# Causal attention in one large kernel: the row sums of the exponentials move from TensorE to GpSimd for the steps off the diagonal

## The chip, the cores and the metric

The kernel runs on one NeuronCore of a Trainium2 chip, as one launch. The metric is the time on the device in microseconds (us). Five engines run side by side: TensorE (PE, matrix products; its weight loads are listed as PEld), VectorE (DVE), ScalarE (ACT), GpSimd (POOL) and the queue of DMAs (SP). They wait for each other through semaphores.

## The reference, cut to what matters

A graph network layer is followed by a transformer block. Here only the attention of the block matters. Its input has T = 3327 rows of 128 channels, there are 4 heads of 32 channels, and 2 heads of keys and values.

```
q = q * cos + _rotate_half(q) * sin
k = k * cos + _rotate_half(k) * sin
k = jnp.repeat(k, NREP, axis=1)
v = jnp.repeat(v, NREP, axis=1)
scores = jnp.einsum('bhtd,bhsd->bhts', q, k) / jnp.sqrt(jnp.float32(HD))
causal = jnp.tril(jnp.ones((Tx, Tx), dtype=bool))
scores = jnp.where(causal[None, None], scores, jnp.float32(-1e+30))
att = jax.nn.softmax(scores, axis=-1)
y = jnp.einsum('bhts,bhsd->bhtd', att, v).transpose(0, 2, 1, 3).reshape(Bx, Tx, Cx)
x = x + y @ wo.T
```

The softmax needs, for each query, the sum of its exponentials over all keys. How this sum is formed is what the change touches.

## The kernel before, in words

The sequence is cut into 26 blocks of 128 rows. Queries are taken in seven chunks, `QCH`: chunks 0 to 5 hold four blocks (512 queries), chunk 6 holds two (256). For a chunk c the loop runs over steps, one block of 128 keys each. A step off the diagonal, a full step, has all the chunk's queries and no mask; there are 4c of them. A diagonal step i covers the queries from block i on (512, 384, 256, 128 columns) and has a mask on its first block. `attention_plan` lists the steps, in all 110: in each chunk the diagonal steps first and then the full ones.

One step n does this, on three engines:

- `scores(n)` on TensorE: keys times queries into `S` (four heads side by side in four banks of PSUM, L1447), then a product that subtracts each query's maximum (`NR`, L1453), and on diagonal steps the mask (L1457). `S` has one buffer, so `scores(n)` waits until the exponentials of step n-1 are done (`s_e`).
- the exponential on ScalarE (L1507), from `S` into `pt`, which has two buffers, taken in turn. One instruction covers the four heads, 2048 elements in each partition when the step is full. It waits until step n-2 has been used up (`s_pv`).
- `values(n)` (L1469): `pt` times V, added up in `O`; and `sums(n)` (L1476): `pt` times a matrix of ones, added up in `D`. Both are four products, one for each head, in separate columns of the array. Their results stay in PSUM over the whole chunk.

The maximum that is subtracted has to be known before the chunk starts, so a second stream of work runs beside this one: for the next chunk the scores are computed once more in bf16 into one of two banks of `M` (L1422, with L1425 for the mask), and VectorE takes the maximum of each product (`max` tasks, L1539). A bank is written again only when the VectorE instruction that read it is done (`s_mr`). The `max` tasks of chunk c+1, 16 x (c+2) of them (56 for the last, narrower chunk), are spread evenly over slots in chunk c: three groups for each step, on all steps but the last. TensorE issues them by hand-written order: `scores(n)`, group 0, `values(n-1)`, group 1, `sums(n-1)`, group 2. After the last `max` task, `shifts` (L1520 to L1530) forms the negative maximum, and a `row` task (L1430, L1544) puts it into `NR`; it sits in the last step of the chunk.

When a chunk is complete, `divide` on VectorE takes the reciprocal of `D` (L1560) and multiplies `O` by it (L1562). `values` of the next chunk's first step waits for that, since `O` and `D` have one buffer each. In VectorE's order `divide` stands ahead of group 2 of the next chunk's first step. A `proj` task (L1436, L1549, L1553) then applies the output weights and adds the result to the rows `XL`.

GpSimd does one memset (L1405) in this stage and no DMA of its own there.

Of the kernel before, what the change touches and what calls it, by code (L numbers as in the profile page):

```python
# [5 lines left out]
P = 128  # L6
# [14 lines left out]
BANK = 512  # L21
# [12 lines left out]
AH, KV, HD = 4, 2, 32  # L34
# [13 lines left out]
ALU = mybir.AluOpType  # L48
ACT = mybir.ActivationFunctionType
# [1282 lines left out]
                pe.matmul(ps[:, base + 3, 0:w], wkp[:], h, start=True, stop=True).then_inc(s_mm, 1)  # L1332


def attention_plan():

    steps, tasks = [], []
    for c, (q0, nb) in enumerate(QCH):
        steps += [(c, q0 + i, i) for i in range(nb)] + [(c, kb, None) for kb in range(q0)]
    tasks = [[[], [], []] for _ in steps]
    first = [next(n for n, s in enumerate(steps) if s[0] == c) for c in range(len(QCH))] + [len(steps)]
    for c in range(len(QCH) - 1):
        nb = QCH[c + 1][1]
        todo = [("max", c + 1, h, s, kc) for kc in range(c + 2) for h in range(AH) for s in range(nb)]
        slots = [(n, g) for n in range(first[c], first[c + 1] - 1) for g in range(3)]
        for k, task in enumerate(todo):  # L1350
            n, g = slots[k * len(slots) // len(todo)]
            tasks[n][g].append(task)
        tasks[first[c + 1] - 1][1].append(("row", c + 1))
        tasks[first[c + 1] + 1][2].append(("proj", c))
    opening = [("max", 0, h, s, 0) for h in range(AH) for s in range(QCH[0][1])] + [("row", 0)]
    closing = [("proj", len(QCH) - 1)]
    number = {}
    for task in opening + [x for groups in tasks for group in groups for x in group] + closing:
        number[task] = len(number)
    return steps, first, tasks, opening, closing, number  # L1360


def attention_program(nc, t, T):
# [9 lines left out]
    Q32, K32, QA, KA, V, XL = (T[k] for k in ("Q32", "K32", "QA", "KA", "V", "XL"))  # L1373
    REP = AH // KV
    steps, first, tasks, opening, closing, number = attention_plan()
    width = [nb * P for _, nb in QCH]

    with ExitStack() as ctx:
        sem = lambda name: ctx.enter_context(nc.semaphore("t_" + name))
        tile = lambda name, shape, dt=F32: ctx.enter_context(nc.sbuf_tensor("t_" + name, shape, dt))  # L1380
# [1 line left out]
        O = ctx.enter_context(nc.psum_tensor("t_O", [P, BANK], F32))  # L1382
        D = ctx.enter_context(nc.psum_tensor("t_D", [P, BANK], F32))
        M = ctx.enter_context(nc.psum_tensor("t_M", [P, 2, BANK], F32))
        pt = tile("pt", [P, 2, AH, BANK])
        os_, rec, wo = tile("os", [P, BANK]), tile("rec", [P, BANK]), tile("wo", [P, C])
        sq = tile("sq", [P, 4, C])
        pm = tile("pm", [P, len(QCH), AH, 4])
        mx, rest = tile("mx", [P, AH, 4]), tile("rest", [P, AH, 4])
        nm = tile("nm", [P, 2, 4, AH, HD], BF16)  # L1390
        NR, two = tile("NR", [P, 2, BANK], BF16), T["two"]
        s_in, s_zero, s_s, s_e, s_pv, s_os, s_rec, s_m, s_mr, s_dve, s_nm, s_sq = map(
            sem, ("in", "zero", "s", "e", "pv", "os", "rec", "m", "mr", "dve", "nm", "sq"))
        block = ctx.enter_context(nc.Block())

        @block.sync
# [6 lines left out]
        @block.gpsimd  # L1403
        def _(g):
            g.memset(nm[:], 0.0).then_inc(s_zero, 1)  # L1405
            g.wait_ge(s_zero, 1)

        @block.tensor
        def _(pe):
            def task(what):  # L1410
                j = number[what]
                bank = M[:, j % 2, :]
                if j >= 2:
                    pe.wait_ge(s_mr, j - 1)
                if what[0] == "max":
                    _, c, h, s, kc = what
                    if (h, s, kc) == (0, 0, 0) and c * BANK in GROUPS[1:3]:
                        pe.wait_ge(T["s_stack"][GROUPS.index(c * BANK)], 16 * STACK_DMAS)
                    masked = kc == c
                    w = (s + 1) * P if masked else BANK  # L1420
                    q = (QCH[c][0] + s) * P
                    m = pe.matmul(bank[:, 0:w], QA[0:STACK, h, q:q + P], KA[0:STACK, h // REP, kc * BANK:kc * BANK + w],  # L1422
                                  start=True, stop=not masked)
                    if masked:
                        m = pe.matmul(bank[:, s * P:w], T["eyeb"][:], T["cmask"][:], start=False, stop=True)  # L1425
                elif what[0] == "row":
                    c = what[1]
                    pe.wait_ge(s_nm, c + 1)
                    for s in range(QCH[c][1]):
                        m = pe.matmul(bank[:, s * P:(s + 1) * P], nm[:, c % 2, s, :, :].rearrange("p h d -> p (h d)"),  # L1430
                                      T["eyeb"][:], start=True, stop=True)
                else:
                    c = what[1]
                    pe.wait_ge(s_os, c + 1)
                    for s in range(QCH[c][1]):
                        m = pe.matmul(bank[:, s * P:(s + 1) * P], os_[:, s * P:(s + 1) * P], wo[:],  # L1436
                                      start=True, stop=True)
                m.then_inc(s_m, 1)

            def scores(n):  # L1440
                c, kb, i = steps[n]
                q0, col, w = QCH[c][0] * P, 0 if i is None else i * P, width[c]
                if n:
                    pe.wait_ge(s_e, n)
                for h in range(AH):
                    r = slice(HD * h, HD * (h + 1))
                    pe.matmul(S[:, h, col:w], K32[r, kb * P:(kb + 1) * P], Q32[r, q0 + col:q0 + w],  # L1447
                              start=True, stop=False, tile_position=(HD * h, 0))
                if n == first[c]:
                    pe.wait_ge(s_mr, number["row", c] + 1)  # L1450
                for h in range(AH):
                    r = slice(HD * h, HD * (h + 1))
                    m = pe.matmul(S[:, h, col:w], two[r, :], NR[r, c % 2, col:w],  # L1453
                                  start=False, stop=i is None, tile_position=(HD * h, 0))
                if i is not None:
                    for h in range(AH):
                        m = pe.matmul(S[:, h, col:col + P], T["eyeb"][:], T["cmaskT"][:], start=False, stop=True)  # L1457
                m.then_inc(s_s, 1)

            def values(n):  # L1460
                c, kb, i = steps[n]
                col, w = 0 if i is None else i * P, width[c]
                pe.wait_ge(s_e, n + 1)
                if c and n == first[c]:
                    pe.wait_ge(s_os, c)
                for h in range(AH):
                    r = slice(HD * h, HD * (h + 1))
                    g = HD * (h // REP)
                    pe.matmul(O[r, col:w], V[:, kb, g:g + HD], pt[:, n % 2, h, col:w],  # L1469
                              start=n == first[c], stop=False, skip_group_check=True, tile_position=(0, HD * h))  # L1470

            def sums(n):
                c, kb, i = steps[n]
                col, w = 0 if i is None else i * P, width[c]
                for h in range(AH):
                    m = pe.matmul(D[HD * h:HD * (h + 1), col:w], T["ones"][:, 0:HD], pt[:, n % 2, h, col:w],  # L1476
                                  start=n == first[c], stop=False, skip_group_check=True, tile_position=(0, HD * h))
                m.then_inc(s_pv, 1)

            pe.wait_ge(s_in, 16)  # L1480
            for what in opening:
                task(what)
            for n in range(len(steps)):
                scores(n)
                for what in tasks[n][0]:
                    task(what)
                if n:
                    values(n - 1)
                for what in tasks[n][1]:
                    task(what)  # L1490
                if n:
                    sums(n - 1)
                for what in tasks[n][2]:
                    task(what)
            values(len(steps) - 1)
            sums(len(steps) - 1)
            for what in closing:
                task(what)

        @block.scalar  # L1500
        def _(a):
            for n, (c, kb, i) in enumerate(steps):
                col, w = 0 if i is None else i * P, width[c]
                a.wait_ge(s_s, n + 1)
                if n >= 2:
                    a.wait_ge(s_pv, n - 1)
                a.activation(pt[:, n % 2, :, col:w], S[:, :, col:w], ACT.Exp,  # L1507
                             scale=float(HD) ** -0.5).then_inc(s_e, 1)

        @block.vector  # L1510
# [593 lines left out]
```

## Time and profile before

| | |
|---|---|
| time, median of 3 runs | 1748.87 us (1748.08 to 1749.73) |
| profiled execution: its own time, its span | 1752.13 us, 1750.2 us |
| TensorE busy | 1463.8 us, 84% of the span |
| VectorE busy | 1069.4 us, 61% |
| ScalarE busy | 652.0 us, 37% |
| GpSimd busy | 102.3 us, 6% |
| the attention stage | about 979 to 1472 us of the span |

The span runs from the first to the last instruction of the execution. A timeline row gives the start, the duration, the engine, the line, the operation, the output and its inputs, the shape, how many instructions were merged into the row, and in brackets how long the engine idled before it and who ended that. Durations of TensorE's products overlap each other, since they are pipelined, so that the time from one start to the next says more than the duration of one.

### The profile page before, as it was taken

How to read it: one execution, taken by the hardware profiler on the slowest of the kernel's cores; microseconds unless marked ns; L12 is line 12 of the kernel's file. 1: busy time of each engine (PE TensorE's matmuls, PEld its weight loads, DVE VectorE, ACT ScalarE, POOL GpSimd, SP SyncE). 2: the span in 40 equal slices, each digit the busy share in tenths (PEclk: the TensorE clock that was granted, in tenths of full speed). 3: DMA queues.
4: the chain of work that ended last, by engine and by line, in shares of the span. 5: the costliest groups of instructions: out<-in, count | busy, mean ns of one | idle time of the engine just before them, and what ended most of it. 6: DMA issues, size and time to landing. Idle time of an engine off the chain costs nothing. (4 is left out here: it accounts for less than half of the span.)

```text
span 1750.2 us, 19547 instructions
## 1 busy us (share of the span) xinstructions
PE 1463.8 (84%) x7830; PEld 698.1 (40%) x7830; DVE 1069.4 (61%) x1428; ACT 652.0 (37%) x582; POOL 102.3 (6%) x109
## 2 busy tenths in 40 slices
PE   3898978699999999995947578989999988059991
PEld 3443348244444444442424122222222235047770
DVE  4555543688888888880766776676765312724462
ACT  3000000577676777671523112323343444013330
POOL 0000000000000000000000000000000000560154
PEclk9899988799999999997978699999999998579995
DMA  3476720322223232202023300000000002122222
GB/s 132 170 250 191 242 79 9 153 100 95 105 90 111 85 116 80 78 1 60 0 75 126 82 1 1 1 1 1 1 1 1 1 1 94 35 84 60 64 79 80
DMA packets 55981, 128.45 MB, mean 73 GB/s; under 512 B 6757, under 2 KB 40333, under 8 KB 52173
## 3 DMA queue, kind: packets, MB, share of 16 engines
q1 hardware_dynamic: 52557, 120.31, 20.8%
q0 software_dynamic: 3328, 6.82, 1.4%
q8 instruction: 65, 1.06, 0.3%
q14 instruction: 31, 0.25, 0.0%
HBM read 109.51 MB, written 13.76 MB: 70 GB/s over the span
## 5 line engine op out<-in xcount | busy, mean ns | idle before, releaser
L633 PE MATMUL m_G<-room,m_hw 128*128 128x512 f32 (+1 forms) x1092 | 442.1, 564 | 6.3 <-DVE room L575 6.3
L1539 DVE TENSOR_REDUCE t_pm<-t_M 128x1 f32<-128x512 f32 (+3 forms) x392 | 233.4, 631 | 139.6 <-PE t_M L1422 96.1
L633 PEld LDWEIGHTS m_G<-room,m_hw 128*128 128x128 f32 x1092 | 208.3, 191 | 242.0 <-issue 225.5
L1507 ACT ACTIVATE t_pt<-t_S 128x2048 f32<-128x2048 f32 (+1 forms) x110 | 168.5, 1532 | 318.6 <-PE t_S L1453 188.6
L300 PE MATMUL a_ps<-a_at,H 128*128 128x512 f32 (+1 forms) x364 | 164.3, 594 | 10.9 <-DVE a_mm L250 10.9
L1422 PE MATMUL t_M<-KA,QA 96*128 96x512 bf16 (+3 forms) x392 | 133.3, 381 | 39.1 <-DVE t_pm L1539 23.5
L575 DVE TENSOR_TENSOR room<-room 128x3328 f32<-128x3328 f32 x42 | 150.8, 3619 | 8.2 <-ACT room L603 5.5
L569 DVE TENSOR_SCALAR room<-NM,Ecol 128x3328 f32<-128x3328 f32 x52 | 101.6, 1953 | 65.5 <-PE m_G L633 63.7
L1422 PEld LDWEIGHTS t_M<-KA,QA 96*128 96x128 bf16 x392 | 34.9, 98 | 208.2 <-DVE t_pm L1539 168.7
L1447 PE MATMUL t_S<-Q,K 32*128 32x512 f32 (+3 forms) x880 | 108.7, 564 | 3.2 <-ACT t_pt L1507 0.6
L1469 PE MATMUL t_O<-t_pt,V 128*32 128x512 f32 (+3 forms) x880 | 102.6, 539 | 6.0 <-DVE t_os L1562 5.9
L605 ACT ACTIVATE room<-room 128x3328 f32<-128x3328 f32 x26 | 77.4, 2977 | 80.6 <-DVE room L569 80.6
L300 PEld LDWEIGHTS a_ps<-a_at,H 128*128 128x128 f32 x364 | 67.6, 197 | 96.9 <-issue 81.0
L1476 PE MATMUL t_D<-t_pt,ones 128*32 128x512 f32 (+3 forms) x880 | 101.4, 534 | 0.0
L1782 DVE TENSOR_TENSOR e_hh<-e_sg,e_ps 128x341 f32<-128x341 f32 x66 | 33.7, 511 | 99.7 <-ACT e_sg L1822 99.7
L1880 PE MATMUL e_ps<-e_w,e_xT 128*128 x264 | 92.2, 473 | 2.4 <-ACT e_xT L1816 0.9
L608 ACT ACTIVATE room<-NM,EcolN 128x3328 f32<-128x3328 f32 x26 | 80.0, 3077 | 14.9 <-PE m_G L633 14.8
L603 ACT ACTIVATE room<-room 128x3328 f32<-128x3328 f32 x26 | 77.4, 2977 | 20.5 <-DVE room L569 20.5
L1742 POOL DMA_INDIRECT xtable<-e_r,e_slot x52 | 51.7, 995 | 539.9 <-DVE e_slot L1647 524.4
L293 ACT COPY NS<-a_ps 128x1792 f32<-128x1792 f32 (+1 forms) x2 | 3.1, 1546 | 204.8 <-PEq L353 204.8
L247 DVE TENSOR_SCALAR room<-a_at 128x1792 fp8e4<-128x1792 f32 (+1 forms) x52 | 53.4, 1026 | 40.9 <-DMA a_at<-in_adjT 40.0
L611 ACT ACTIVATE room<-room 128x3328 f32<-128x3328 f32 x26 | 77.4, 2978 | 0.8
(264 smaller groups left out, 1657.1 us busy)
## 6 DMA issues: line engine op xcount, KB each, us to landing
a_at<-in_adjT SPq DMA_DIRECT2D x26, 896.0 KB, 4.6
room<-in_adjT SPq DMA_DIRECT2D x14, 1664.0 KB, 6.9
a_at<-in_adjT SPq DMA_DIRECT2D x26, 768.0 KB, 4.3
XR<-in_adjT SPq DMA_DIRECT2D x6, 1664.0 KB, 7.0
H<-in_adjT SPq DMA_DIRECT2D x6, 1664.0 KB, 6.8
e_xt<-xtable SPq DMA_DIRECT2D x15, 256.0 KB, 3.1
ytable<-e_y SPq DMA_DIRECT2D x15, 256.0 KB, 2.4
q_cs<-in_rope SPq DMA_DIRECT2D x1, 3328.0 KB, 11.2
```

What stands on the lines that cost most here:

```text
L300: m = pe.matmul(ps[:, a:a + w], H[:, b.row, :], at[:, b.slot, a:a + w], start=b.start, stop=False, skip_group_check=True)
L569: v.tensor_scalar(ys[n % NY], NM[:, h, :], Ecol[:, b * EROWS + h:b * EROWS + h + 1], 0.0, ALU.add, ALU.min).then_inc(s_z, 1)
L575: v.tensor_tensor(ys[n % NY], ys[n % NY], slots[b % NA], ALU.mult).then_inc(s_w, 1)
L608: a.activation(ys[(n + 2) % NY], NM[:, 2, :], ACT.Relu, scale=-1.0, bias=EcolN[:, b * EROWS + 2:b * EROWS + 3]).then_inc(s_relu, 1)
L633: m = pe.matmul(G[:, k, 0:w], hw[:, b % 2, h * C:(h + 1) * C], ys[n % NY][:, c0:c0 + w], start=(n == 0), stop=(n == HEADS * NB - 1), skip_ ...
L1422: m = pe.matmul(bank[:, 0:w], QA[0:STACK, h, q:q + P], KA[0:STACK, h // REP, kc * BANK:kc * BANK + w], start=True, stop=not masked)
L1447: pe.matmul(S[:, h, col:w], K32[r, kb * P:(kb + 1) * P], Q32[r, q0 + col:q0 + w], start=True, stop=False, tile_position=(HD * h, 0))
L1469: pe.matmul(O[r, col:w], V[:, kb, g:g + HD], pt[:, n % 2, h, col:w], start=n == first[c], stop=False, skip_group_check=True, tile_position ...
L1476: m = pe.matmul(D[HD * h:HD * (h + 1), col:w], T["ones"][:, 0:HD], pt[:, n % 2, h, col:w], start=n == first[c], stop=False, skip_group_che ...
L1507: a.activation(pt[:, n % 2, :, col:w], S[:, :, col:w], ACT.Exp, scale=float(HD) ** -0.5).then_inc(s_e, 1)
L1539: v.tensor_reduce(pm[:, kc, h, s:s + 1], bank[:, 0:w], AX, ALU.max).then_inc(s_mr, 1)
L1880: m = pe.matmul(ps[:, 1 + i + 2 * (n % 2), 0:HID], xT[:, g % 2, at:at + P], w[:, ds(e, 1), :].rearrange("p a c -> p (a c)"), start=True, s ...
```

## The change

Three things change in `attention_plan` and `attention_program`.

1. In chunks 1 to 5 the full steps no longer have a `sums` product. GpSimd adds their exponentials element by element into one tile `acc` of 128 x 4 x 512 fp32: the first add of a chunk takes the first two full steps, each further one takes `acc` and one more step, which makes 4c-1 adds in chunk c and 55 in all. After the last diagonal step's `sums` TensorE waits for the last add and multiplies `acc` by the ones once, four products, into `D`.
2. The diagonal steps of every chunk come after its full steps. The slots for `max` tasks now leave out the last two steps of a chunk, not the last one.
3. `pt` has three buffers. The exponential of step n waits for the use of step n-3 by TensorE, and where that step is added up on GpSimd, for its add too.

Chunk 0 has no full step, and chunk 6 keeps its `sums` in every step.

```diff
-        steps += [(c, q0 + i, i) for i in range(nb)] + [(c, kb, None) for kb in range(q0)]
+        steps += [(c, kb, None) for kb in range(q0)] + [(c, q0 + i, i) for i in range(nb)]
...
-        slots = [(n, g) for n in range(first[c], first[c + 1] - 1) for g in range(3)]
+        slots = [(n, g) for n in range(first[c], first[c + 1] - 2) for g in range(3)]
...
+    pooled = [c in POOLED and i is None for c, kb, i in steps]
+    adds, freed = [], {}
+    for c in POOLED:
+        ns = [n for n in range(first[c], first[c + 1]) if pooled[n]]
+        adds += [(c, ns[0], ns[1])] + [(c, None, n) for n in ns[2:]]
...
-        pt = tile("pt", [P, 2, AH, BANK])
+        pt, acc = tile("pt", [P, PT, AH, BANK]), tile("acc", [P, AH, BANK])
...
+            for k, (c, n0, n1) in enumerate(adds):
+                if n0 is not None and k:
+                    g.wait_ge(s_pv, first[c])
+                if k:
+                    g.wait_ge(s_add, k)
+                g.wait_ge(s_e, n1 + 1)
+                one = acc[:] if n0 is None else pt[:, n0 % PT, :, :]
+                g.tensor_tensor(acc[:], one, pt[:, n1 % PT, :, :], ALU.add).then_inc(s_add, 1)
...
             def sums(n):
                 c, kb, i = steps[n]
-                col, w = 0 if i is None else i * P, width[c]
-                for h in range(AH):
-                    m = pe.matmul(D[HD * h:HD * (h + 1), col:w], T["ones"][:, 0:HD], pt[:, n % 2, h, col:w],
-                                  start=n == first[c], stop=False, skip_group_check=True, tile_position=(0, HD * h))
+                if pooled[n]:
+                    return
+                opens = all(pooled[x] for x in range(first[c], n))
+                m = total(pt[:, n % PT, :, :], 0 if i is None else i * P, width[c], opens)
+                if c in POOLED and n + 1 == first[c + 1]:
+                    pe.wait_ge(s_add, last_add[c])
+                    m = total(acc, 0, width[c], False)
                 m.then_inc(s_pv, 1)
...
-                if n >= 2:
-                    a.wait_ge(s_pv, n - 1)
+                if n >= PT:
+                    a.wait_ge(s_pv, n - PT + 1)
+                    if pooled[n - PT]:
+                        a.wait_ge(s_add, freed[n - PT])
```

(`total(source, col, w, opens)` is the four products with ones that stood in `sums`; `PT` is 3, `POOLED` is chunks 1 to 5.)

## Rows read from the trace of the kernel before

**Rows 1.** The page's first part: busy time, share and instructions by engine.
```profile
PE 1463.8 (84%) x7830; PEld 698.1 (40%) x7830; DVE 1069.4 (61%) x1428; ACT 652.0 (37%) x582; POOL 102.3 (6%) x109
```

**Rows 2.** Windows from reciprocal to reciprocal; length; PE, PEld, DVE, ACT, POOL; clock, DMA.
```profile
1025.43:1072.38 46.95, 40.22 (x315) 12.67 (x315) 33.59 (x64) 12.46 (x8) 0.00 (x0) 0.96 0.00 1
1072.38:1136.00 63.62, 59.00 (x446) 17.16 (x445) 45.03 (x82) 19.97 (x12) 0.00 (x0) 0.95 0.00 1
1136.00:1217.16 81.16, 76.60 (x573) 21.85 (x571) 55.38 (x96) 27.48 (x16) 0.00 (x0) 0.96 0.00 1
1217.16:1313.96 96.80, 92.63 (x699) 24.80 (x698) 65.04 (x111) 34.98 (x20) 0.00 (x0) 0.98 0.00 1
1313.96:1410.79 96.83, 94.13 (x764) 25.47 (x767) 41.28 (x70) 41.64 (x24) 0.00 (x0) 0.98 0.00 1
1410.79:1467.26 56.47, 49.89 (x728) 23.93 (x728) 5.67 (x11) 25.17 (x25) 0.00 (x0) 0.94 0.01 2
```

**Rows 3.** The timeline of TensorE, one full step of chunk 4.
```profile
1264.24 1.14 PE L1447 MATMUL t_S<-Q,K 32*128 32x512 f32 x8
1265.21 0.39 PE L1453 MATMUL t_S<-t_NR,two 32*128 32x512 bf16 x4
1265.53 0.61 PE L1422 MATMUL t_M<-KA,QA 96*128 96x512 bf16 x2
1266.07 1.07 PE L1469 MATMUL t_O<-t_pt,V 128*32 128x512 f32 x8
1267.07 0.39 PE L1422 MATMUL t_M<-KA,QA 96*128 96x512 bf16 x1
1267.39 1.06 PE L1476 MATMUL t_D<-t_pt,ones 128*32 128x512 f32 x8
1268.39 0.60 PE L1422 MATMUL t_M<-KA,QA 96*128 96x512 bf16 x2
1268.92 1.14 PE L1447 MATMUL t_S<-Q,K 32*128 32x512 f32 x8
```

**Rows 4.** The timeline of ScalarE, exponentials of chunk 5.
```profile
1324.37 1.02 ACT L1507 ACTIVATE t_pt<-t_S 128x1024 f32<-128x1024 f32 x1 [7.32 <-PE t_S L1457]
...
1330.45 1.88 ACT L1507 ACTIVATE t_pt<-t_S 128x2048 f32<-128x2048 f32 x1 [2.23 <-PE t_S L1453]
1333.78 1.88 ACT L1507 ACTIVATE t_pt<-t_S 128x2048 f32<-128x2048 f32 x1 [1.45 <-PE t_S L1453]
...
1405.62 1.88 ACT L1507 ACTIVATE t_pt<-t_S 128x2048 f32<-128x2048 f32 x1 [1.89 <-PE t_S L1453]
```

**Rows 5.** Timelines of TensorE and VectorE, maxima in a run (chunks 0 and 1).
```profile
997.16 0.39 PE L1422 MATMUL t_M<-KA,QA 96*128 96x512 bf16 x1 [0.21 <-DVE t_pm L1539]
...
1021.96 0.60 PE L1422 MATMUL t_M<-KA,QA 96*128 96x512 bf16 x2
1023.12 0.39 PE L1422 MATMUL t_M<-KA,QA 96*128 96x512 bf16 x1 [0.57 <-DVE t_pm L1539]
...
1022.37 3.14 DVE L1539 TENSOR_REDUCE t_pm<-t_M 128x1 f32<-128x512 f32 x5 [1.71 <-PE t_M L1422]
```

**Rows 6.** GpSimd's group in this stage; VectorE's timeline, adds behind the attention.
```profile
L1405 POOL MEMSET t_nm<- 128x1024 bf16 x1 | 1.0, 951 | 977.2 <-POOLq L1225 977.2
...
1473.83 2.50 DVE L96 TENSOR_TENSOR e_r<-XL,e_inv 128x512 f32<-128x512 f32 x4
```

**Rows 7.** Timelines of VectorE and TensorE, from chunk 3 to chunk 4.
```profile
1217.16 3.36 DVE L1560 RECIPROCAL t_rec<-t_D 128x512 f32<-128x512 f32 x1
...
1222.22 1.42 PE L1469 MATMUL t_O<-t_pt,V 128*32 128x512 f32 x8
...
1224.54 1.87 PE L1476 MATMUL t_D<-t_pt,ones 128*32 128x512 f32 x8
1226.34 1.16 PE L1436 MATMUL t_M<-t_wo,t_os 128*128 128x128 f32 x8
...
1228.60 0.71 PE L1447 MATMUL t_S<-Q,K 32*128 32x256 f32 x8
```

More of the change, by code:

```diff
@@ L1332, in _ @@
                 pe.matmul(ps[:, base + 3, 0:w], wkp[:], h, start=True, stop=True).then_inc(s_mm, 1)
+PT = 3
+POOLED = range(1, 6)
 def attention_plan():
@@ L1376, in attention_program @@
     width = [nb * P for _, nb in QCH]
+    pooled = [c in POOLED and i is None for c, kb, i in steps]
[4 more added lines that the diff above has]
+    for k, (c, n0, n1) in enumerate(adds):
+        freed.update({n: k + 1 for n in (n0, n1) if n is not None})
+    last_add = {c: max(k + 1 for k, add in enumerate(adds) if add[0] == c) for c in POOLED}
     with ExitStack() as ctx:
@@ L1391, in attention_program @@
         NR, two = tile("NR", [P, 2, BANK], BF16), T["two"]
-        s_in, s_zero, s_s, s_e, s_pv, s_os, s_rec, s_m, s_mr, s_dve, s_nm, s_sq = map(
-            sem, ("in", "zero", "s", "e", "pv", "os", "rec", "m", "mr", "dve", "nm", "sq"))
+        s_add, s_in, s_zero, s_s, s_e, s_pv, s_os, s_rec, s_m, s_mr, s_dve, s_nm, s_sq = map(
+            sem, ("add", "in", "zero", "s", "e", "pv", "os", "rec", "m", "mr", "dve", "nm", "sq"))
         block = ctx.enter_context(nc.Block())
@@ L1406, in _ @@
             g.wait_ge(s_zero, 1)
+            for k, (c, n0, n1) in enumerate(adds):
+                if n0 is not None and k:
[5 more added lines that the diff above has]
+                g.tensor_tensor(acc[:], one, pt[:, n1 % PT, :, :], ALU.add).then_inc(s_add, 1)
         @block.tensor
@@ L1468, in values, with total @@
                     g = HD * (h // REP)
-                    pe.matmul(O[r, col:w], V[:, kb, g:g + HD], pt[:, n % 2, h, col:w],
-                              start=n == first[c], stop=False, skip_group_check=True, tile_position=(0, HD * h))
+                    m = pe.matmul(O[r, col:w], V[:, kb, g:g + HD], pt[:, n % PT, h, col:w],
+                                  start=n == first[c], stop=False, skip_group_check=True, tile_position=(0, HD * h))
+                if pooled[n]:
+                    m.then_inc(s_pv, 1)
+            def total(source, col, w, opens):
+                for h in range(AH):
+                    m = pe.matmul(D[HD * h:HD * (h + 1), col:w], T["ones"][:, 0:HD], source[:, h, col:w],
+                                  start=opens, stop=False, skip_group_check=True, tile_position=(0, HD * h))
+                return m
             def sums(n):
                 c, kb, i = steps[n]
-                col, w = 0 if i is None else i * P, width[c]
-                for h in range(AH):
-                    m = pe.matmul(D[HD * h:HD * (h + 1), col:w], T["ones"][:, 0:HD], pt[:, n % 2, h, col:w],
-                                  start=n == first[c], stop=False, skip_group_check=True, tile_position=(0, HD * h))
+                if pooled[n]:
+                    return
[4 more added lines that the diff above has]
+                    m = total(acc, 0, width[c], False)
                 m.then_inc(s_pv, 1)
@@ L1504, in _ @@
                 a.wait_ge(s_s, n + 1)
-                if n >= 2:
-                    a.wait_ge(s_pv, n - 1)
-                a.activation(pt[:, n % 2, :, col:w], S[:, :, col:w], ACT.Exp,
+                if n >= PT:
+                    a.wait_ge(s_pv, n - PT + 1)
+                    if pooled[n - PT]:
+                        a.wait_ge(s_add, freed[n - PT])
+                a.activation(pt[:, n % PT, :, col:w], S[:, :, col:w], ACT.Exp,
                              scale=float(HD) ** -0.5).then_inc(s_e, 1)
```

## The prediction, made before the changed kernel ran

> **What bounds the kernel now.** I read the page's busy shares first [rows 1]: TensorE is busy 84% of the span, VectorE 61%, GpSimd 6%. An average over many stages says little about one, so the second view is the windows from one chunk's reciprocal to the next [rows 2]. There TensorE is busy 40.2 of 47.0 us in chunk 1, 76.6 of 81.2 in chunk 3, 94.1 of 96.8 in chunk 5. VectorE follows it in the early chunks (33.6 of 47.0) and falls back in chunk 5 (41.3 of 96.8). So TensorE sets the pace, and work taken off it should count. The third view, TensorE's timeline over one full step of chunk 4 [rows 3], shows how. From 1264.24 to 1268.92 is 4.68 us, with no idle time: 1.29 for the scores, 0.54 for a pair of maxima, 1.00 for `values`, 0.32 for one maximum, 1.00 for `sums`, 0.54 for a pair. The reader should see also what is interleaved: maxima come two by two, with a product of 1.00 between them.
>
> **What the removed products are worth, alone.** A full step of chunk c in 1 to 5 loses 1.00 us of TensorE; chunk c has 4c of them. The one behind the divide cost more, 1226.34 - 1224.54 = 1.80, since TensorE had stood idle before it and ran at the lower of its two clocks (1.87 in rows 7 against 1.06 in rows 3). The total over `acc` adds 1.00 back for each chunk. Chunk c so gives 4c + 0.8 - 1.0: 3.8, 7.8, 11.8, 15.8 and 19.8 us, together 59.
>
> **What the maxima take back.** `M` has two banks, and without `sums` groups 1 and 2 form one run. What a run costs stands in [rows 5]: two products at 1021.96, the third only at 1023.12, 1.16 later, after 0.57 of waiting for VectorE; from then on one product every 0.60 (0.39 and 0.21 of idle; VectorE's five reductions take 3.14, 0.63 each). A run of three costs 1.16 + 0.32 = 1.48, a run of four 2.08. Apart, with `sums` between, they cost 0.54 + 0.32 = 0.86 and 1.08. So 0.62 or 1.00 of the 1.00 saved comes back. The `sums` product was cover for the reductions.
>
> How often each happens follows from the plan. Chunk 4 issues 96 maxima in 18 x 3 = 54 slots, which repeats as (2,2,2), (2,1,2), (2,2,1): 1.00 comes back once, 0.62 twice, mean 0.75. I charge this to 4c - 2 steps of a chunk (one lies in the divide's stall, one beside narrow diagonal steps). Chunk 4: -15.8 + 14 x 0.75 = -5.3. Chunk 3 has 80 maxima in 42 slots, nearly all pairs, mean 0.89: -11.8 + 10 x 0.89 = -2.9. Chunk 2 has 64 in 30 slots, four of them with three maxima: some 1.03 for each of 6 steps, -1.6. Chunk 1 has 48 in 18 slots, mostly three: a slot of three waits by itself, and 3.3 of its 3.8 come back, -0.5 (it can't do better than -3.8; I allow +1). In chunk 5 only 56 maxima lie in 66 slots, so a run has at most two and nothing comes back.
>
> **The adds.** No instruction of the trace adds on GpSimd. Its nearest row is the memset [rows 6], 0.951 us for 1024 elements of 2 bytes. By elements one stream of 2048 takes 1.9 us, by bytes 3.8. An add reads two streams and writes one. The lower end is 1.9, if all run together; 3.8 is two streams by elements, 5.7 three, and the upper end, two streams by bytes, 7.6. VectorE's adds [rows 6] take 2.50 for four of 512 elements. GpSimd's row is the nearer one, and I see no reason why streams should overlap fully or not at all; I take 4.6 with its semaphores, near the middle of 3.8 and 5.7.
>
> The Trainium skill prices this very operation (GPSIMD Engine Reference, section 3, Performance versus the Vector engine): 4497 ns for an fp32 add of 2048 elements against 2293 ns on VectorE, and it advises against elementwise work there. By its 4.5 the sum below would be some 2 us lower. VectorE's 2.50 here fits it; for GpSimd no row does yet.
>
> Where does 4.6 bind? A full step takes an exponential, and step n's waits for the add of n-3. In chunks 1 to 4 the new steps last 4.3 to 4.9 (chunk 4: (4.91 + 4.31 + 4.31)/3 = 4.5), so the adds fall behind by 0.1 a step at most, which three buffers and the diagonal steps absorb. In chunk 5 the steps took (1405.62 - 1333.78)/18 = 3.99 [rows 4]. Without `sums` TensorE needs 2.99, the chain scores, exponential, scores allows 3.33 (1333.78 - 1330.45), and the adds 4.6: **GpSimd becomes the bound there.** Count from the reciprocal at 1313.96. The third step's exponential began at 1324.37, +10.4; it comes 1.8 earlier and, full width, ends at about +11.0 (0.5 more of scores, 1.88 of exponential). The second add starts then, and 18 adds of 4.6 end at 93.8. Behind the last: exponential of 256 columns 1.0 (row 1324.37), the last diagonal score 0.6, `values`, row and `sums` at 256 columns 1.5, the next scores 0.7, the last `values` and `sums` 0.7, the total 1.0, together some 6. That is 99.8 against 96.8, **+3.0**, where TensorE alone would have given -12.
>
> **What is moved.** The diagonal steps' products are the same in another place. The divide's stall stays: the reciprocal's 3.36 [rows 7] begins behind the total as it did behind the last `sums`, and `values` waits for the same product with `O`. The total's wait for the last add costs nothing as long as four diagonal steps (some 11 us) lie between. The memset of GpSimd is done before. SP's queue and the DMAs are not passed by anything. In chunk 0, 32 maxima go into 6 slots, not 9; VectorE paces them either way, and the last two steps now run behind them: -2 to +3, I take +1. The last two steps of a chunk have no maxima as cover, but `shifts` and the row still find two steps of 2 us. The end of chunk 6 is narrower by half a `values` and a `sums`, -0.5.
>
> **The sum.** +1 - 0.5 - 1.6 - 2.9 - 5.3 + 3.0 - 0.5 = -6.8 us. The profiled execution took 1752.1, span 1750.2; the median of the runs is 1748.9, 3.3 lower. The difference is made inside the span and applies to both: 1742 us. A change within 0.2% (3.5 us) could not be told from none.
>
> **The rivals.**
> - *The maxima take nothing back* (VectorE keeps up, the pairs spread). For it: VectorE is busy only 65 of 96.8 us in chunk 4 [rows 2]. Against: rows 5 show the wait itself. Chunks 1 to 3 would give 3.8, 7.8, 11.8, and chunk 4, then bound by adds (12.8 + 14 x 4.6 + 6 = 83.2), 13.6: -33.5, 1715 us.
> - *The add is cheap*, 3.8 or less. Chunk 5: 11.0 + 18 x 3.8 + 6 = 85.4, that is -11.4; total -21.2, 1728 us. Below 3.3 nothing more comes, since the exponentials bind.
> - *The add is dear: slower than before.* Each 0.1 us on it costs chunk 5 1.8; from 5.0 us on it decides, at which the sum is zero. At 5.7 chunk 5 adds 19.8 and chunk 4 ends at 12.8 + 14 x 5.7 + 6 = 98.6, 7.1 worse: +20, 1769 us. At 7.6 chunks 2 and 3 are bound as well, and it is some +100.
> - *TensorE's clock falls in chunk 5*, where it would idle 1.6 of each 4.6 us. After idling near the divide it ran at the lower level (1.87 for 1.06, rows 7). At that level its 3.0 of a step become some 5.5, 0.9 above the add; over all 20 steps +18, 1760 us. Against: pauses of 1.6, not the 3 to 5 of the divide.
> - *GpSimd and VectorE block each other.* VectorE's few instructions with two inputs in SBUF (L1528, L1553) could wait for a running add, 4.6 at most each. `shifts` has 3 to 4 us of cover, and L1553 comes when GpSimd waits for the third step's exponential. I price it at 0 to 8 us, 1746 us. The Trainium skill has such a lock (SBUF - State Buffer, Who interferes with whom) for instructions with two SBUF inputs, and none for reductions out of PSUM; no row here shows it.
> - *The change does nothing measurable*: 1749 us.
>
> **Chances.** My forecast 0.44 (its own range 1734 to 1749), no give-back 0.12, cheap add 0.16, dear add 0.14, clock 0.07, blocking 0.04, no effect 0.03. Of the 0.44 about 0.32 lies below -0.2% and 0.11 within. With the two fast rivals (0.28) that makes faster 0.60; within 0.2%: 0.11 + 0.03 + 0.02 of the blocking and 0.02 of a dear add near 5.0: 0.18; slower 0.22. The range runs from 1720 to 1764: it leaves out most of the no-give-back case (0.08) and adds above 5.5 us (0.10).
>
> **What the new profile should show.** L1476 with 880 - 240 + 20 = 660 products. 55 adds on GpSimd, about 4.5 us each. In chunk 4 runs of three and four maxima with waits of 0.2 to 0.6 for VectorE, steps of 4.3 and 4.9. In chunk 5 exponentials 4.6 apart that wait for the add, window near 100 us; in chunks 1 to 4 near 46, 62, 78 and 91. The window of chunk 6 about the same. I am wrong if the add's duration is off by more than 0.4, if chunk 4's steps fall under 4.2, or if products in chunk 5 last twice as long as in chunk 4.

## The result, and the profile after

The changed kernel takes 1744.87 us (median of 20 runs, 1743.49 to 1746.61), the kernel before 1748.41 (20 runs beside them, 1746.24 to 1751.51). The ratio is 0.998, with a 95% interval from 0.9974 to 0.9986: 3.5 us less, about half of the 6.8 that were forecast. The interval leaves out 1, but the change is about as small as the 0.2% that the prediction had named as the least that can be told from none. The profiled execution of the changed kernel took 1745.23 us, with a span of 1743.4. This span is 6.8 us shorter than the profiled one before, but that is no confirmation of the forecast: 3.5 us of it lie in the attention's windows below. The other 3.3 lie ahead of the first exponential (1.5) and behind the last reciprocal (1.8), where both kernels have the same work.

The page's first part after the change:

```profile
PE 1415.0 (81%) x7390; PEld 688.1 (39%) x7390; DVE 1069.6 (61%) x1428; ACT 651.9 (37%) x582; POOL 350.9 (20%) x164
```

TensorE has 440 entries fewer than the 7830 of [rows 1] and 48.8 us less of busy time (the trace counts each fp32 product of this stage as two, so these are 220 products). The time fell by 3.5. So some 45 us that TensorE does not work any more are waited for.

The windows between reciprocals, as in [rows 2], one row for each of chunks 1 to 6. (One bound in [rows 2] is off: the reciprocal of chunk 2 began at 1135.81, not at 1136.00, so that chunks 2 and 3 of the kernel before took 63.4 and 81.4 us, as in the table below.)

```profile
1025.03:1073.00 47.97, 37.70 (x292) 12.16 (x292) 33.64 (x64) 12.46 (x8) 13.51 (x3) 0.96 0.00 1
1073.00:1135.29 62.29, 51.37 (x388) 15.61 (x387) 43.74 (x79) 19.97 (x12) 31.56 (x7) 0.97 0.00 1
1135.29:1215.97 80.68, 69.38 (x485) 20.59 (x484) 54.67 (x96) 27.48 (x16) 49.70 (x11) 0.92 0.00 1
1215.97:1307.18 91.21, 78.42 (x579) 23.55 (x577) 63.70 (x110) 34.99 (x20) 67.77 (x15) 0.98 0.00 1
1307.18:1407.18 100.00, 78.50 (x612) 22.45 (x615) 44.10 (x70) 41.65 (x24) 85.89 (x19) 0.95 0.00 1
1407.18:1462.24 55.06, 48.86 (x732) 23.72 (x732) 5.67 (x11) 25.17 (x25) 0.00 (x0) 0.97 0.01 2
```

The reader should see two things. In chunk 4 TensorE is busy 78.4 of 91.2 us: 14.2 us of work went, and 5.6 us of time. In chunk 5 GpSimd is busy 85.9 of 100.0 us, and the window is longer than the 96.8 of before. The rows behind both follow: first TensorE's timeline over a full step of five maxima and one of six in chunk 4, against [rows 3].

```profile
1244.79 1.14 PE L1467 MATMUL t_S<-Q,K 32*128 32x512 f32 x8
1245.75 0.39 PE L1473 MATMUL t_S<-t_NR,two 32*128 32x512 bf16 x4
1246.08 0.61 PE L1442 MATMUL t_M<-KA,QA 96*128 96x512 bf16 x2
1246.62 1.06 PE L1489 MATMUL t_O<-t_pt,V 128*32 128x512 f32 x8
1247.61 0.63 PE L1442 MATMUL t_M<-KA,QA 96*128 96x512 bf16 x2
1248.79 0.39 PE L1442 MATMUL t_M<-KA,QA 96*128 96x512 bf16 x1 [0.55 <-DVE t_pm L1572]
1249.39 0.39 PE L1442 MATMUL t_M<-KA,QA 96*128 96x512 bf16 x1 [0.21 <-DVE t_pm L1572]
1249.71 1.14 PE L1467 MATMUL t_S<-Q,K 32*128 32x512 f32 x8
```

Where the sums product stood, TensorE waits 0.55 us for VectorE's reduction and 0.21 for the next. This step, of six maxima, takes 1249.71 - 1244.79 = 4.92. The one before it, of five, takes 1244.79 - 1240.47 = 4.32.

Second, the adds, from the page's costliest groups:

```profile
L1426 POOL TENSOR_TENSOR t_acc<-t_acc,t_pt 128x2048 f32<-128x2048 f32 x50 | 225.9, 4517 | 42.6 <-ACT t_pt L1540 39.7
```

And ScalarE's timeline in chunk 5, against [rows 4]:

```profile
1331.95 1.88 ACT L1540 ACTIVATE t_pt<-t_S 128x2048 f32<-128x2048 f32 x1 [1.45 <-PE t_S L1473]
1335.78 1.88 ACT L1540 ACTIVATE t_pt<-t_S 128x2048 f32<-128x2048 f32 x1 [1.95 <-POOL t_acc L1426]
1340.39 1.88 ACT L1540 ACTIVATE t_pt<-t_S 128x2048 f32<-128x2048 f32 x1 [2.73 <-POOL t_acc L1426]
1344.98 1.88 ACT L1540 ACTIVATE t_pt<-t_S 128x2048 f32<-128x2048 f32 x1 [2.72 <-POOL t_acc L1426]
```

The first exponentials of the chunk come 3.33 apart, as long as the three buffers are free. From 1335.78 on they wait for the adds, and they come 4.6 apart.

### The profile page after: what moved, and what is told of

Its sections match the earlier page's. It is cut to its first block and busy times, and to the rows that moved or that the text cites. A ratio compares the mean times of both kernels' runs of the same rounds, so it can differ in the third digit from the quotient of the medians.

```text
span 1743.4 us, 18777 instructions
## 1 busy us (share of the span) xinstructions
PE 1415.0 (81%) x7390; PEld 688.1 (39%) x7390; DVE 1069.6 (61%) x1428; ACT 651.9 (37%) x582; POOL 350.9 (20%) x164
## 5 line engine op out<-in xcount | busy, mean ns | idle before, releaser
L1572 DVE TENSOR_REDUCE t_pm<-t_M 128x1 f32<-128x512 f32 (+3 forms) x392 | 229.5, 630 | 133.5 <-PE t_M L1442 91.3
L1426 POOL TENSOR_TENSOR t_acc<-t_acc,t_pt 128x2048 f32<-128x2048 f32 x50 | 225.9, 4517 | 42.6 <-ACT t_pt L1540 39.7
L1442 PE MATMUL t_M<-KA,QA 96*128 96x512 bf16 (+3 forms) x392 | 135.5, 387 | 63.4 <-DVE t_pm L1572 48.8
L1467 PE MATMUL t_S<-Q,K 32*128 32x512 f32 (+3 forms) x880 | 110.8, 574 | 21.5 <-ACT t_pt L1540 18.5
```

The source lines that it names most:

```text
L1426: g.tensor_tensor(acc[:], one, pt[:, n1 % PT, :, :], ALU.add).then_inc(s_add, 1)
L1572: v.tensor_reduce(pm[:, kc, h, s:s + 1], bank[:, 0:w], AX, ALU.max).then_inc(s_mr, 1)
```

## The experiments

Eleven kernels were run. Ten build on the changed one; cheap_max_before has its edit in the kernel before. The table gives the windows of all of them, in us: from the first exponential to the first reciprocal for chunk 0, from reciprocal to reciprocal for the others. Each row of windows is one profiled execution. The last column is the ratio to the kernel before, timed on the same chip.

| kernel | c0 | c1 | c2 | c3 | c4 | c5 | c6 | ratio |
|---|---|---|---|---|---|---|---|---|
| before | 31.0 | 47.0 | 63.4 | 81.4 | 96.8 | 96.8 | 56.5 | 1 |
| changed | 32.2 | 48.0 | 62.3 | 80.7 | 91.2 | 100.0 | 55.1 | 0.998 |
| order_only | 32.2 | 49.5 | 64.2 | 80.3 | 95.9 | 96.3 | 55.3 | 1.0012 |
| no_chunk5 | 32.3 | 48.0 | 62.3 | 80.7 | 91.2 | 94.7 | 55.2 | 0.9952 |
| cheap_max | 27.8 | 47.3 | 56.8 | 71.1 | 83.7 | 100.0 | 56.4 | 0.9824 |
| cheap_max_before | 26.7 | 44.0 | 59.9 | 78.9 | 96.1 | 95.2 | 56.5 | 0.991 |
| half_add | 32.0 | 48.0 | 62.3 | 80.7 | 91.2 | 81.0 | 55.2 | 0.9868 |
| chunk5_3of4 | 32.1 | 48.0 | 62.3 | 80.7 | 91.2 | 84.5 | 55.1 | 0.9895 |
| leave_one | 30.8 | 48.7 | 63.5 | 77.3 | 92.5 | 99.8 | 56.3 | 0.9962 |
| two_buffers | 32.0 | 47.9 | 62.3 | 80.7 | 91.2 | 101.5 | 55.2 | 0.9993 |
| probe | 32.1 | 48.0 | 62.3 | 80.7 | 91.2 | 100.0 | 55.1 | not timed |
| spread | 32.1 | 49.3 | 62.2 | 79.3 | 90.7 | 92.9 | 56.1 | 0.994 |
| combined | 31.0 | 49.1 | 61.3 | 76.8 | 96.1 | 85.0 | 56.4 | 0.9907 |

### order_only: the order, the slots and the buffers without GpSimd

```diff
-POOLED = range(1, 6)
+POOLED = range(0)
```

> The changed kernel without its GpSimd part: every step has its product with ones again, the diagonal steps still stand last, the maxima still leave out two steps, three buffers of exponentials. My account (the change gains only by removed products, chunk 4 above all): 1749, within 2.5 us of the kernel before, chunk windows near 48, 63.5, 81.5, 97, 97, 55. Rival (the order and the buffers made the gain of 3.5 us): 1745, as the changed kernel.

Measured: 1750.28 us, ratio 1.0012 (1.0003 to 1.0021), 2 us slower than before. The rival is out. By the ratios the order, with slots that leave out two steps, costs 2.1 us (0.5 to 3.7), and GpSimd's part brings the changed kernel from 1.0012 to 0.998, 5.6 us. Chunk 1 is the dear one, 49.5 against 47.0, which I had not expected at that size: its 48 maxima now stand in 18 slots, most with three, and a slot of three waits by itself: in this window TensorE waits 8.1 us in all for VectorE's maxima, where it waited 6.0 before. The granted clock is not the reason, with 0.97 against 0.96.

### no_chunk5: chunk 5 keeps its sums on TensorE

```diff
-POOLED = range(1, 6)
+POOLED = range(1, 5)
```

> GpSimd adds in chunks 1 to 4 alone; chunk 5 has its product with ones in every step. My account (the adds bind chunk 5, 4.6 us a step against 4.0): window of chunk 5 back from 100.0 to about 97, in all 1741.5. Rival (the removed products of chunk 5 pay, and something else costs what is missing): slower than the changed kernel, up to 1755.

Measured: 1740.4 us, ratio 0.9952 (0.9938 to 0.9965). Chunk 5 takes 94.7 us instead of 100.0, the others are unchanged to 0.2. The adds in chunk 5 don't pay, they cost 5 us. That is 2 us more than the 3.0 I had charged, for without them chunk 5 is also shorter than the 96.8 of before, at a granted clock of 1.00 where [rows 2] have 0.98. Why the clock is better there was not tried.

### cheap_max and cheap_max_before: reductions at about half their length

```diff
-                    v.tensor_reduce(pm[:, kc, h, s:s + 1], bank[:, 0:w], AX, ALU.max).then_inc(s_mr, 1)
+                    v.tensor_reduce(pm[:, kc, h, s:s + 1], bank[:, 0:w // 2], AX, ALU.max).then_inc(s_mr, 1)
```

> The changed kernel with each maximum taken over the first half of its columns alone, so that VectorE's reductions take about half as long and part of each maximum is left out. My account (the removed products are given back because reductions lose their cover): chunks 1 to 4 come down to about 43, 55, 70 and 84 us, chunk 5 stays at 100 as the adds bind it; 1716 in all. Rival (TensorE waits in these chunks for exponentials, adds or its clock): chunks 1 to 4 stay within 2 us, 1745.

> The kernel before with the same half reductions. Its TensorE is busy in chunks 2 to 5 anyway: 1737, of it some 8 us in the opening and chunk 0 and 4 in chunk 1; chunks 3 to 5 stay within 2 us. So beside the changed kernel with the same cut the change would be worth some 20 us, not 3.5. Rival: both gain the same by the cut, and the change stays worth 3.5 us.

Measured: 1717.39 and 1732.47 us, ratios 0.9824 (0.9809 to 0.9839) and 0.991 (0.9895 to 0.9925). With short reductions the change is worth 15 us, not 3.5, though not the 20 that I had said. This is the sharpest test of the give-back, since TensorE's work is the same as in the changed kernel. Chunks 2, 3 and 4 fall to 56.8, 71.1 and 83.7 us, against 55, 70 and 84 foretold. Not all of this is waiting: in chunk 2 the clock is 0.97 with and without the cut, but in chunk 3 it is 0.98 instead of 0.92 and in chunk 4 1.00 instead of 0.98. TensorE's timeline of cheap_max in chunk 4:

```profile
1220.99 0.61 PE L1442 MATMUL t_M<-KA,QA 96*128 96x512 bf16 x2
1221.52 1.06 PE L1489 MATMUL t_O<-t_pt,V 128*32 128x512 f32 x8
1222.52 0.60 PE L1442 MATMUL t_M<-KA,QA 96*128 96x512 bf16 x2
1223.43 0.72 PE L1442 MATMUL t_M<-KA,QA 96*128 96x512 bf16 x2 [0.30 <-DVE t_pm L1572]
1224.08 1.14 PE L1467 MATMUL t_S<-Q,K 32*128 32x512 f32 x8
```

The run of four takes 1224.08 - 1222.52 = 1.56, where it took 1249.71 - 1247.61 = 2.10. I missed chunk 1: 47.3, not 43. Its window has a clock of 0.86, where the kernel before with the same cut has 0.96 and 44.0. So part of what the cut could give there went to the clock, and the kernel as a whole came out 1.4 us above my number. For cheap_max_before I was 4.5 us too high: VectorE's reductions held chunks 2 and 3 of the kernel before back too, by 3.5 and 2.5 us.

### half_add: an add of half the length

```diff
+            g.memset(acc[:], 1.0)
...
-                one = acc[:] if n0 is None else pt[:, n0 % PT, :, :]
-                g.tensor_tensor(acc[:], one, pt[:, n1 % PT, :, :], ALU.add).then_inc(s_add, 1)
+                one = acc[:, 0:2, :] if n0 is None else pt[:, n0 % PT, 0:2, :]
+                g.tensor_tensor(acc[:, 0:2, :], one, pt[:, n1 % PT, 0:2, :], ALU.add).then_inc(s_add, 1)
```

> The changed kernel with the adds of GpSimd over two of the four heads only, 1024 elements and some 2.3 us instead of 4.5; the sums of the other two heads are left out for the full steps. My account: chunks 1 to 4 stay within 1 us, since adds do not bind there, and chunk 5 falls from 100 to about 84, with exponentials 3.33 apart; 1729 in all. Rival (adds hold chunks 1 to 4 back as well, by their buffers or by VectorE): those chunks fall by 2 us or more each.

Measured: 1726.01 us, ratio 0.9868 (0.9853 to 0.9883). GpSimd's group in half_add:

```profile
L1427 POOL TENSOR_TENSOR t_acc<-t_acc,t_pt 128x1024 f32<-128x1024 f32 x50 | 117.3, 2346 | 128.0 <-ACT t_pt L1541 128.0
```

Chunks 1 to 4 stay where they were to 0.1 us, though each add now takes 2.35 us instead of 4.52. So adds bind nothing there, and the rival is out. Chunk 5 falls by 19 us to 81.0; I had said 84. Its exponentials come 3.33 apart all through:

```profile
1331.41 1.88 ACT L1541 ACTIVATE t_pt<-t_S 128x2048 f32<-128x2048 f32 x1 [1.45 <-PE t_S L1474]
1334.74 1.88 ACT L1541 ACTIVATE t_pt<-t_S 128x2048 f32<-128x2048 f32 x1 [1.45 <-PE t_S L1474]
```

### chunk5_3of4: as many adds as GpSimd can do in time

```diff
-    pooled = [c in POOLED and i is None for c, kb, i in steps]
+    pooled = [c in POOLED and i is None and (c < 5 or kb % 4 < 3) for c, kb, i in steps]
```

> The changed kernel, but in chunk 5 one full step in four keeps its product with ones on TensorE, so that 15 of 20 steps are added on GpSimd. My account: steps of 3.33, 3.33, 3.33 and 4.0 against three adds of 4.6 a round, 14.0 against 13.8: chunk 5 near 86, 1731 in all. Rival (with GpSimd this near its limit the adds still bind, or TensorE's clock falls): chunk 5 over 92.

Measured: 1730.26 us, ratio 0.9895 (0.988 to 0.991), 18 us under the kernel before and 14.6 under the changed one; chunk 5 at 84.5 us. This is the best kernel of the study that computes the whole reference. It is the same mechanism put to use: three adds of 4.6 just fit into a round of four steps. In the later rounds the exponentials come 3.33, 3.33, 3.33 and 4.24 apart, 14.2 us in all, and three adds take 13.8.

### two_buffers: without the third buffer

```diff
-PT = 3
+PT = 2
```

> The changed kernel with two buffers of exponentials instead of three. My account: an exponential waits for the add of the step before last; where adds do not bind there is room, and where they do the next add runs beside the exponential. Within 2 us of the changed kernel, 1745 to 1747. Rival (the third buffer is what hides GpSimd's 4.5 us): chunks 2 to 4 longer by a microsecond or more for each few steps, 1760 or more.

Measured: 1747.75 us, ratio 0.9993 (0.9983 to 1.0003). Chunks 0 to 4 do not change; chunk 5, where the adds bind, takes 1.5 us more. That is what the third buffer is worth by the windows; the ratios say 2.3 us, with intervals that overlap. The whole is 0.75 us above my range, and the rival with its 1760 is out: the third buffer is not what hides the adds in chunks 1 to 4.

### leave_one and combined: the slots

```diff
-        slots = [(n, g) for n in range(first[c], first[c + 1] - 2) for g in range(3)]
+        slots = [(n, g) for n in range(first[c], first[c + 1] - 1) for g in range(3)]
```

> The changed kernel with the maxima spread over all steps of a chunk but the last, as in the kernel before, not over all but the last two. My account (fewer slots with three maxima in chunk 1, fewer runs of four in the others): chunk 1 1.5 us shorter, chunks 2 to 4 within 1.5, 1743 in all. Rival (the row of maxima comes too late for the next chunk's first scores): every chunk about 1 us longer, 1750.

> The kernel chunk5_3of4 with the maxima spread over all steps of a chunk but the last, as in leave_one. If the 2.8 us by which leave_one beat the changed kernel belong to its slots, 1727.5. Rival (they were TensorE's clock in chunk 3, 77.3 against 80.7 us, with chunks 1 and 2 longer, and fall another way each time the program shifts): between 1728 and 1732, with single chunk windows off by 1 to 3 us in both directions, and the clock of the window with them.

leave_one took 1742.08 us, ratio 0.9962 (0.9949 to 0.9976), which looks like a gain of 3 us. The windows don't show where from. Its profiled execution was the slowest of its five, 1745.61 us, no faster than the changed kernel's, and its seven windows add up to 469.0 us against 469.4. Within them nothing went as I had expected: chunk 1 is longer (48.7), chunks 2 and 4 too, and chunk 3 shorter by 3.3 us at a clock of 0.96 instead of 0.92. combined has the same edit beside chunk5_3of4, and takes 1731.53, ratio 0.9907 (0.9891 to 0.9924), not better than chunk5_3of4 alone. There the low clock sits in chunks 1 (0.86) and 4 (0.93, 96.1 us against 91.2). The windows of combined for chunks 3 and 4:

```profile
1133.85:1210.66 76.81, 65.16 (x485) 20.00 (x484) 54.66 (x97) 27.48 (x16) 49.70 (x11) 0.98 0.00 1
1210.66:1306.80 96.14, 82.61 (x579) 23.88 (x577) 64.04 (x110) 34.99 (x20) 67.72 (x15) 0.93 0.00 1
```

The rival of the second expectation holds: the low stretches move from chunk to chunk. They do so even where the work is the same. combined differs from leave_one in chunk 5 alone, and yet chunk 2 takes 61.3 us against 63.5, at clocks of 0.97 and 0.92, and chunk 4 takes 96.1 against 92.5, at 0.93 and 0.98. In chunk 2 TensorE waits 2.98 us behind the divide and runs `values` at the lower clock (1.94) in both kernels; then combined has its next scores at the higher clock and leave_one still at the lower one:

```profile
1083.92 1.14 PE L1467 MATMUL t_S<-Q,K 32*128 32x512 f32 x8
```

```profile
1084.89 2.09 PE L1467 MATMUL t_S<-Q,K 32*128 32x512 f32 x8
```

Each of these is one execution. What the slots are worth by themselves stays open.

### probe: do VectorE and GpSimd block each other?

```diff
...
+            step(v.memset(pa[:], 1.0))
...
+                if c == 5 and i is None and kb >= 4:
+                    if kb % 3 == 0:
+                        step(v.tensor_scalar(pb[:, :, :, 0], pa[:, 0], -1.0, None, ALU.mult))
+                    elif kb % 3 == 1:
+                        step(v.tensor_tensor(pa[:, 2], pa[:, 0], pa[:, 1], ALU.add))
+                    else:
+                        step(v.tensor_reduce(pa[:, 2, 0, 0:1], pa[:, 0].rearrange("p a b -> p (a b)"), AX, ALU.max))
```

> The changed kernel with one small VectorE instruction more in each full step of chunk 5, where GpSimd adds without a pause. In turn: a tensor_scalar from fp32 to strided bf16 (the form of L1560), an add of two SBUF inputs, and a reduction with one SBUF input; none takes over 0.3 us alone. If VectorE and GpSimd share a port as a lock, the first two last until the running add ends, up to 4.5 us each, and the reduction does not; chunk 5 stays near 100 to 105, as the maxima there have room. Rival (the 3.48 us of L1560 was something else): all three stay under 0.5 us.

(`pa` and `pb` are two small tiles of their own.) The kernel was run once, for its profile, and not timed. VectorE's timeline in its chunk 5, each of the three forms on 16 elements:

```profile
1337.20 2.72 DVE L1611 TENSOR_TENSOR t_pa<-t_pa 128x16 f32<-128x16 f32 x1
...
1341.65 0.16 DVE L1613 TENSOR_REDUCE t_pa<-t_pa 128x1 f32<-128x16 f32 x1
...
1345.18 3.98 DVE L1609 TENSOR_SCALAR t_pb<-t_pa 128x16 bf16<-128x16 f32 x1
```

GpSimd's timeline there, four adds merged, 4.59 from one to the next:

```profile
1335.38 18.29 POOL L1427 TENSOR_TENSOR t_acc<-t_acc,t_pt 128x2048 f32<-128x2048 f32 x4
```

The adds end near 1335.38 + 4.59 = 1339.9 and, two later, near 1349.1; the two blocked instructions end at 1339.92 and 1349.16. They lasted until the add was done: 2.3 to 3.3 us for the six with two inputs in SBUF, 0.9 to 4.5 for the five from fp32 to bf16. The five reductions took 0.16 each. Chunk 5 took 100.0 us all the same, since the adds bind it and VectorE has room. The Trainium skill says this (SBUF - State Buffer, Who interferes with whom): instructions with two SBUF inputs or in a mode with two ports contend with GpSimd, `tensor_reduce` does not, and the later one blocks fully. The trace agrees: the form with two inputs waits, the reduction does not, and the add that came first isn't stretched. That the instruction from fp32 to bf16 runs in such a mode can't be seen in a trace; that it waits can.

### spread: maxima between the two parts of the scores

```diff
-            def scores(n):
+            def scores(n, between=()):
...
+                for what in between:
+                    task(what)
                 if n == first[c]:
                     pe.wait_ge(s_mr, number["row", c] + 1)
...
-                scores(n)
+                scores(n, held)
+                held = tasks[n][2] if n and pooled[n - 1] else []
...
-                for what in tasks[n][2]:
+                for what in [] if held else tasks[n][2]:
                     task(what)
```

> The kernel chunk5_3of4 with group 2 of the maxima moved, where the sums product is gone, between the two parts of the next step's scores, so that each pair of maxima has a product behind it again. Nothing is left out. My account (the reductions lost their cover): steps with six maxima 4.6 instead of 4.9 us, chunks 2 to 4 shorter by 2 us each (chunk 4 then meets the adds at 4.6), 1724 in all. Rival (the waits only move to another group): within 1.5 us of chunk5_3of4, 1730.

Measured: 1739.56 us, ratio 0.994 (0.9927 to 0.9953), by the ratios 8 us slower than chunk5_3of4. My account of this edit failed. Chunks 3 and 4 gain 1.3 and 0.5 us, and chunk 1 loses 1.4, at a clock of 0.93 instead of 0.96; TensorE's timeline of spread in chunk 4 has a first wait of 0.24 instead of 0.55, since the short product with `NR` (0.3 us) covers little:

```profile
1255.45 0.61 PE L1442 MATMUL t_M<-KA,QA 96*128 96x512 bf16 x2
1255.99 0.40 PE L1475 MATMUL t_S<-t_NR,two 32*128 32x512 bf16 x4
1256.63 0.39 PE L1442 MATMUL t_M<-KA,QA 96*128 96x512 bf16 x1 [0.24 <-DVE t_pm L1576]
1257.23 0.39 PE L1442 MATMUL t_M<-KA,QA 96*128 96x512 bf16 x1 [0.21 <-DVE t_pm L1576]
```

In chunk 5 the maxima now lie on the chain from scores to exponential, which binds there: most exponentials come 3.77 apart instead of 3.33, which over the full steps makes some 5 of the 8.4 us by which it goes from 84.5 to 92.9. The other 3 us lie behind the divide, where the edit has also put the output product (L1456) between the two parts of the scores, and TensorE is at the lower clock (scores of 2.09); these two were not told apart.

## Why the prediction was right, and where it was off

Measured beside forecast, chunk by chunk, from the table: chunk 0 +1.1 (+1), chunk 1 +1.0 (-0.5), chunk 2 -1.1 (-1.6), chunk 3 -0.7 (-2.9), chunk 4 -5.6 (-5.3), chunk 5 +3.2 (+3.0), chunk 6 -1.4 (-0.5). The sum is -3.5, the difference of the medians too. The forecast was 3.3 us too hopeful: 1.5 of it in chunk 1, 2.2 in chunk 3, 0.5 in chunk 2, less 0.9 in chunk 6 and small change.

**What the removed products are worth, alone: right as a price, too high as a sum.** I had put it at 59 us. Over the windows of chunks 1 to 5 TensorE is busy 47.2 us less. Where the clocks are equal the price holds: TensorE's busy time in chunk 5 is 92.3 us in no_chunk5 and 73.8 in half_add, both at 1.00, 18.5 less for twenty products gone and one total added, where I had reckoned 19.0. The most is missing where the changed kernel has a lower clock than the one before: 7.4 of 11.8 us in chunk 3 (0.92 against 0.96) and 15.6 of 19.8 in chunk 5 (0.95 against 0.98). The count that I gave for L1476 was wrong: I took 240 products from 880 entries, where each product is two. It is 880 - 480 + 40 = 440, and the trace has 440.

**What the maxima take back: right in kind, too small in chunks 1 and 3.** Runs of three and four wait as [rows 5] did, 0.55 and 0.21; steps take 4.32 and 4.92 against 4.31 and 4.91 worked out. TensorE's waits for VectorE's maxima grow from 3.8, 3.8 and 3.3 us in chunks 2, 3 and 4 of the kernel before to 10.0, 10.6 and 12.2. That the reductions cause it is shown by cheap_max. In chunk 4, 91.2 - 83.7 = 7.5 us go when the reductions are halved, and 7.0 us of such waits are left; the adds don't bind even there, for the last one ends at 1270.89 and the total that needs it starts at 1277.27. In chunk 1 the step was mis-sized: I let 3.3 of 3.8 us come back, and 4.8 did. order_only shows what I had put at nothing there, the new order and the fewer slots: they alone make chunk 1 longer by 2.5, and GpSimd takes 1.5 off again.

**Chunk 3, the term that was off most (2.2 us): the clock behind the divide.** I assumed that TensorE comes back to the higher clock as early as before. Two stretches of 14 us of the changed kernel, the first 0.7 us behind the reciprocal of chunk 2, the second 4.0 behind that of chunk 3:

```profile
1136.00:1150.00 14.00, 10.30 (x46) 3.25 (x39) 9.94 (x19) 1.88 (x1) 4.51 (x1) 0.63 0.00 0
1220.00:1234.00 14.00, 11.78 (x68) 3.89 (x68) 10.10 (x24) 3.24 (x2) 8.34 (x2) 0.88 0.00 0
```

Taken from the reciprocals themselves they have 0.66 and 0.88, and the kernel before has 0.76 and 0.88. In the first stretch TensorE goes on at the lower clock into the next step's scores and values, where the kernel before was back at the higher one by then (its 256 columns of scores at 1149.04 take 0.71, as in [rows 7]):

```profile
1147.82 2.09 PE L1467 MATMUL t_S<-Q,K 32*128 32x512 f32 x8
...
1151.24 1.94 PE L1489 MATMUL t_O<-t_pt,V 128*32 128x512 f32 x8
...
1155.27 1.14 PE L1467 MATMUL t_S<-Q,K 32*128 32x512 f32 x8
```

The scores took 1150.27 - 1147.82 = 2.45 us where they take 1.29 at the higher clock, `values` 1153.10 - 1151.24 = 1.86 instead of 1.00: 2.0 us together, about the size of the miss. leave_one and combined have chunk 3 at 77.3 and 76.8 with clocks of 0.96 and 0.98, though their maxima stand in other slots. So the clock carries it, as far as these rows go. The changed kernel, no_chunk5, half_add and chunk5_3of4 all have the low stretch in the same place (80.7), but leave_one and combined differ in chunks 2 and 4, where their work is the same. So the order of the work alone doesn't decide it; what does stays open. The prediction had put this term at nothing.

**The adds: right.** An add takes 4.517 us, 4.59 with its semaphores, against 4.6 assumed between ends of 1.9 and 7.6. So close a hit was luck as far as the rows went: they bounded it no better than that, and by my own sum the kernel would have been slower than before at 5.7. The Trainium skill's 4497 ns (GPSIMD Engine Reference, section 3, Performance versus the Vector engine) for the same operation is within 20 ns of the trace. Its advice to keep such work on VectorE was not tried: every run here sets GpSimd against TensorE, and there the adds cost nothing that shows in chunk 4 (half_add), and too much in all twenty steps of chunk 5. That adds bind chunk 5 alone is shown from three sides: no_chunk5, half_add and chunk5_3of4 change that chunk by -5.3, -19 and -15.5 us and leave the others alone. That its window came out 0.2 from the forecast is in part errors that cancel: the second add began at +10.2 instead of +11.0, the 18 adds took 82.7 instead of 82.8, and what followed took 7.2 instead of 6.

**What is moved: mostly right.** The total's wait for the last add never showed in chunks 1 to 4. What did show, in chunk 5, is that an instruction of `shifts` on VectorE had to wait for the add that GpSimd was at:

```profile
1396.58 3.48 DVE L1560 TENSOR_SCALAR t_nm<-t_mx 128x8 bf16<-128x8 f32 x1
1400.09 0.17 DVE L1561 SCALAR_TENSOR_TENSOR t_rest<-t_mx,t_nm 128x8 f32<-128x8 f32 x1
```

**The rivals.** No give-back, the cheap add and the dear one are refuted by rows above. Blocking exists, and mostly hit another instruction than the two that I had named: L1527 of the kernel before (L1560 here) waited, an instruction with one input that takes 0.20 us elsewhere, and L1528 did not, since the add was over by then. L1553 (L1586 here) was blocked once, behind the divide of chunk 5, 1.03 us instead of 0.28: the first add of the chunk was still running, where I had expected GpSimd to pause. That this cost nothing fits the 0.2 us by which chunk 5 missed, but no run took the blocking away. The falling clock in chunk 5 happened for three stretches, after pauses of 1.4 to 1.8 us. The first two (1360.69, scores of 1.34 instead of 1.14 and `values` of 1.94; 1388.25, scores of 1.58) cost nothing, because the adds bind there. The third lies behind the last add, where TensorE works without a pause: `sums` of 256 columns and the next scores take 1405.38 - 1402.99 = 2.4 us together, where the same work takes 1.3 at the higher clock. That is nearly all of the 1.2 us by which the end of the chunk was longer than forecast.

```profile
1402.99 1.08 PE L1496 MATMUL t_D<-t_pt,ones 128*32 128x256 f32 x8
1404.00 1.24 PE L1467 MATMUL t_S<-Q,K 32*128 32x256 f32 x8
1405.02 0.44 PE L1473 MATMUL t_S<-t_NR,two 32*128 32x256 bf16 x4
1405.38 0.65 PE L1489 MATMUL t_O<-t_pt,V 128*32 128x128 f32 x8
```

## What to carry to other kernels

A product taken off the busiest engine is worth its length only if nothing else used it as cover: look at what is issued on both sides of it, and work out what they cost once they are adjacent. A slow engine can take over work at no cost that shows here as long as its pace stays under the step's, so give it a share of the steps (here three in four), not all or none. Compare stages at the same granted clock before you credit an edit with a microsecond or two.

## What the runs showed of the hardware that was not expected

A VectorE instruction on 16 elements lasted up to 4.46 us while GpSimd ran an fp32 add of 2048, for the form from fp32 to bf16 as well as for two SBUF inputs; a reduction took 0.16 beside it. GpSimd's fp32 add took 4.517 us for 2048 elements and 2.346 for 1024. TensorE's granted clock fell to the lower of its two levels not only behind the divide's pause of 3 us but three times in chunk 5 behind steps with pauses of 1.4 to 1.8 us. Two kernels that do the same work up to chunk 5 (leave_one and combined) had such stretches of different length behind the same divides, and single windows of theirs differ by 2 to 4 us for it (chunk 4: 92.5 at a clock of 0.98, 96.1 at 0.93), with the whole changing by little.
